# Second attention: the reciprocal and the division of the second image's rows ahead of the slot operations

**Profiler page.** How to read it: one execution, slowest core, us unless ns; L and a number is a source line. 1 busy time by engine, 2 the same in 40 slices (tenths; PEclk the granted TensorE clock), 3 DMA queues, 4 the chain that set the end, 5 groups by cost and what they waited for, 6 DMA issues and landing times. The chain is left out here.

```text
span 1926.7 us, 44918 instructions
## 1 busy us (share of the span) xinstructions
PE 1665.9 (86%) x13213; PEld 1207.3 (63%) x13214; DVE 1179.1 (61%) x4869; ACT 1080.6 (56%) x2574; POOL 1170.1 (61%) x1173
## 2 busy tenths in 40 slices
PE   4999999984268874699999999999994999999996
PEld 2666666663146653366666666666652898998995
DVE  2899888873813002678888888888854333444332
ACT  2666666652335532366776776767741555555553
POOL 2455655531057875126766767767656587878876
PEclk8999999995579886699999999999997999999998
DMA  8999999922014433311111111111112455555553
GB/s 201 236 222 229 223 221 229 229 61 59 7 35 78 67 52 66 94 35 46 54 53 46 57 49 52 52 51 51 43 35 60 66 72 66 68 69 66 71 67 40
DMA packets 257798, 172.42 MB, mean 89 GB/s; under 512 B 25598, under 2 KB 250656, under 8 KB 257632
## 3 DMA queue, kind: packets, MB, share of 16 engines
q1 hardware_dynamic: 206432, 134.16, 28.4%
q0 software_dynamic: 50112, 35.64, 14.0%
q10 hardware_dynamic: 1088, 0.53, 0.1%
HBM read 117.64 MB, written 52.40 MB: 88 GB/s over the span
## 5 line engine op out<-in xcount | busy, mean ns | idle before, releaser
L2388 POOL DMA_INDIRECT out_dram<-r_yw,r_idx x212 | 331.6, 1564 | 94.5 <-issue 47.8
L2270 POOL DMA_INDIRECT rows_scratch<-routed_row,slot_u x256 | 254.2, 993 | 179.2 <-DVE slot_u L2209 116.2
L2453 ACT ACTIVATE r_hT<-r_p_up,r_b1T 128x256 f32<-128x256 f32 x424 | 191.5, 474 | 123.7 <-PE r_p_up L2428 72.6
L1935 ACT ACTIVATE a_probsT<-a_p_sc 98x392 f32<-98x392 f32 x384 | 173.8, 500 | 119.2 <-PE a_p_sc L1692 75.7
L2416 PEld LDWEIGHTS r_p_y<-w_all,r_hT 128*128 128x128 f32 x1696 | 223.3, 192 | 11.3 <-issue 0.3
L2428 PE MATMUL r_p_up<-r_xgT,r_w1e 128*128 128x256 f32 x848 | 221.3, 384 | 10.2 <-DVE r_w1e L2468 9.5
L2416 PE MATMUL r_p_y<-w_all,r_hT 128*128 x1696 | 224.2, 276 | 0.0
L449 PE MATMUL p_embed<-pix,w_pix 96*128 96x392 f32 x512 | 208.4, 514 | 3.5 <-ACT pix L570 3.5
L2040 DVE TENSOR_REDUCE a_negmax<-a_p_max 98x2 bf16<-98x392 f32 x256 | 132.7, 560 | 66.1 <-PE a_p_max L1657 62.9
L2428 PEld LDWEIGHTS r_p_up<-r_xgT,r_w1e 128*128 128x128 f32 x848 | 146.2, 193 | 23.4 <-issue 9.1
L723 POOL TENSOR_SCALAR vare<-mv 98x4 f32<-98x4 f32 x64 | 30.0, 469 | 205.2 <-DVE mv L708 178.2
(11 more groups left out here) (381 smaller groups left out, 4100.7 us busy)
## 6 DMA issues: line engine op xcount, KB each, us to landing
img<-in_x_dram SPq DMA_DIRECT2D x192, 196.0 KB, 4.3
img<-in_x_dram SPq DMA_DIRECT2D x192, 189.0 KB, 4.5
r_xg<-rows_scratch SPq DMA_DIRECT2D x106, 130.0 KB
xn_scratch<-xn SPq DMA_DIRECT2D x32, 196.0 KB
h_scratch<-h SPq DMA_DIRECT2D x32, 196.0 KB
h<-h_scratch SPq DMA_DIRECT2D x32, 196.0 KB
h3b<-h_scratch SPq DMA_DIRECT2D x32, 196.0 KB
out_dram<-h SPq DMA_DIRECT2D x32, 196.0 KB
```

The lines of the kernel that those rows point to most:

```text
L1935: act.activation(probsT[:, u % 2, i, :], p_sc[i % 2][:, 0:2 * PAIR], ACT.Exp).then_inc(exped, 1)
L2270: pool.indirect_dma_start(rows_dram, bass.IndirectOffsetOnAxis(ap=slot_u[:, u % ROWS, c, t:t + 1], axis=0), row[:, u % ROWS, c, t, :], Non ...
L2388: pool.indirect_dma_start(acc_dram, bass.IndirectOffsetOnAxis(ap=idx[:, (k - 3) % 4, t:t + 1], axis=0), yw[:, (k - 3) % 4, t, :], None, co ...
L2453: act.activation(hT[:, (k - 1) % 2, f, :], p_up[f][:, 0:G], ACT.Silu, bias=b1T[:, bass.ds(e * FC + f, 1)]).then_inc(act_h, 1)
```

**Timings so far.**

| | us |
|---|---|
| median of 3 runs | 1921.98 (1918.13 to 1924.01) |
| profiled execution, its own time | 1928.51 |
| span of the profile | 1926.7 |
| 1000 to 1400 us, a stretch of the second attention: PE busy | 396.56 of 400 |
| the same stretch: DVE busy | 341.60 |
| the same stretch: ACT busy | 283.91 |
| the same stretch: POOL busy | 274.26 |

**Task.**

```python
q = (x @ Wq.T).reshape(b, t, h, s)      # 8 heads of 16; k and v alike
q = _layernorm(q, q_gamma, q_beta)      # over the 16 of a head; k alike
scores = jnp.einsum('bqhs,bkhs->bhqk', q, k) * scale   # then the causal mask
attn = jax.nn.softmax(scores, axis=-1)
out = jnp.einsum('bhqk,bkhs->bqhs', attn, v).reshape(b, t, e)
out = out @ Wo.T + bo
...
h = h + out
logits = _layernorm(h) @ Wg + bg
w, idx = jax.lax.top_k(logits, 2)       # each token goes to two of eight experts
w = jax.nn.softmax(w, axis=-1)
```

**Patch.** VectorE's `sums(1)` and `divide(1)` (a reciprocal of 98x16 and a multiplication of 98x256, out of `p_av`) move ahead, from behind the slot operations to between them and the maxima of the same round. One step of `newton` stands between the two.

```diff
                 newton(1)
                 maxes(4, 6, 3)
+                sums(1)
                 newton(1)
+                divide(1)
                 if on[7]:
                     dve.wait_ge(slotted, s_st.base + 5)
                     s_st.mark(dve.tensor_reduce(slot_f[:], oh[:], X, ALU.add))
@@
                     assert s_st.k == N["slotted"], s_st.k
                 newton(1)
                 newton(1)
-                sums(1)
-                divide(1)
                 maxes(6, 8, 3)
                 newton(1)
```

**Forecast.** It took TensorE, VectorE and GpSimd, waiting on each other in one ring, to bound the kernel. 27 x 0.5 = 13.5 us, less 1 us for the first rounds, gives 1922 + 12.5 = 1934.5 us, between 1926 and 1941.

**Effect.** About level: a run takes 0.38% more time than it did.

The kernel became slower: 1927.51 us (median of 37 executions, 1923.01 to 1934.66) against 1921.07 us before (37 executions, 1909.52 to 1931.67). The ratio is 1.0038, 95% interval 1.0028 to 1.0048, or 7.3 us (5.4 to 9.2); the medians themselves differ by 6.4 us. The profiled execution took 1932.05 us, its span is 1930.3 us; the granted TensorE clock was 1.00 from 1000 to 1400 us here too.

The account below looks back on a forecast made before the run.

Parts of the forecast that it names:

- what bounds the stretch: From VectorE's slots to qkn: GpSimd, idle until the slots, runs without pause; TensorE, out of work, waits 0.34 us for qkn.
- the ring: TensorE, VectorE and GpSimd bound the kernel in turn: slots, scatters, qkn, TensorE's products, maxima, next slots; slot delay lengthens the round.
- the size in a round: VectorE's pair costs 0.68 us, an inverse-root step hides 0.1 to 0.2 us; slots, scatters and qkn come about 0.5 us later.
- the wait for o_n: TensorE's 0.32 us wait goes, as o_n is ready some 0.9 us earlier; lost again waiting for maxima, then qkn.
- the term for the rounds outside the ring: The first rounds, with no slots yet, may keep 1 us of the gain at o_n; subtracted from the sum.
- The term for the 27 rounds: Rounds with slots behind them and a qkn ahead: 27 x 0.5 = 13.5 us added.
- the case that half of the delay is taken up by slack further round the ring: Slack elsewhere among the three engines absorbs half the slots' delay, giving 1928 us.
- The rival: TensorE's own stream holds the round; 0.32 us before o_n won in about 27 rounds, 8 us: 1914 us; over 0.3% faster: 0.07.

**Why the time went up by 7 us and not by 13.**

**The main cause.** In the steady rounds the slots of VectorE release GpSimd, which does two scatters and then the multiplication that makes qkn, 4.28 us in all, and TensorE has been waiting for qkn. The reciprocal and the division ahead of the slots made them 0.49 us later, and the round went from 20.28 to 20.82 us. That lateness of the slots is the cause and not the early division was shown from both sides. With the division early but behind the slots a round took 20.25 us and the kernel as long as before (ratio 1.0009, 0.9992 to 1.0025). With the division in its old place and a spare operation of 0.57 us ahead of the slots these were late by the same 0.49 us, a round took 20.76 us and the kernel 0.92% more (0.69 to 1.15%). That run made o_n late as well, but the change made o_n early and the slots as late, and its round is as long; so the late slots are what the two long rounds have in common.

**Right: what bounds the stretch.** The prediction read the ring from three rows: GpSimd idle until the slots, no pause up to qkn (there are 0.30 us between the two scatters, for which the profile names no wait), TensorE waiting 0.34 us for qkn. The idle time and the wait grew, the stretch from the scatters to the end of qkn held at 4.28 us; the wait became 0.83 us where it had said 0.8 or more. One reading was too strong: that TensorE had no work left. Its weight loads waited, but its matmuls were busy for 396.56 of 400 us by the profile, which models their ends; by that, the ring and TensorE's own stream were nearly equal in length.

**Right: the size in a round.** It took 0.68 us for the pair less what an inverse-root step hides, about 0.5 us; the slots came 0.49 us later and the round grew by 0.54 us. Its 27 x 0.5 = 13.5 us stands against 13.3 us measured in the 27 rounds of the two traces. With the division early in those rounds alone the kernel took 1930.13 us against 1916.43 us, 13.7 us more (ratio 1.0072, 1.0045 to 1.0099).

**Right in the end, wrong on the way: the wait for o_n.** The prediction said that the 0.32 us won there would be lost in the waits for the maxima and for qkn. It was worth next to nothing indeed, but it was lost sooner: the next score products then waited 0.32 us for ScalarE's exponentials, and the wait for the maxima stayed at 0.25 us. With the division early but behind the slots the wait for qkn stayed at 0.33 us and the round got 0.03 us shorter.

**Wrong: the term for the rounds outside the ring.** The prediction took 1 us off, for the filling rounds. The gain is larger and was measured by itself: with the division early only in the rounds that have no qkn of a next round behind their slots, the kernel took 1913.38 us against 1916.43 us, 3 us less (ratio 0.9983, 0.9968 to 0.9997, or 0.6 to 6 us). It is not in the filling rounds: from the first qkn to the fifth it was 78.2 us before and 78.4 us in that kernel. The traces put it in the drain. There two rounds together took 34.4 to 34.5 us with the early division (three traces) and 38.1 to 45.8 us with the late one (five traces), of which part goes back in the last stretch; with it the drain took 57.9 us before, 54.6 us after the change and 54.1 us in that kernel. One late trace (the division early in the 27 rounds alone) came as low as 54.9 us, so that the late division costs there in every execution is not shown. In these rounds TensorE is no longer held by qkn. With the late division it stood still for 1.0 to 1.7 us ahead of a score product, for which the profile names no wait, so how the division's place brings this about is not shown, and its granted clock over the two rounds was 0.79 to 1.00 (0.79 and 0.84 in one trace, mostly near 0.9), with the early one 1.00. The two parts add up to 1.0072 x 0.9983 = 1.0055, or 10.6 us; the whole change measured 7.3 us (5.4 to 9.2). The intervals of the parts are wide enough for that. Whether another 3 us has a place of its own stays open. The two traces can't close the balance: from the first qkn to the fifth the changed kernel took 83.0 us, though its program up to there is that of the kernel with 78.4 us, and the first qkn came 10.4 us earlier than before, though nothing ahead of it was changed.

**How near the number came.** The forecast was a rise of 12.5 us and 1934.5 us; measured were a rise of 7.3 us and 1927.51 us, in the lower part of the range. The term for the 27 rounds was right, and the gain outside of them was too small. The prediction also gave 1928 us for the case that half of the delay is taken up by slack further round the ring. That this number nearly came out is chance: there was no such slack, the rounds grew by the whole delay.

**The clock in the drain.** In the kernel before, TensorE was busy for 0.79 of 2.00 us from 1424 to 1426 us at a granted clock of 1.00, and from 1428 to 1430 us the clock was 0.50, the lower of its two levels, 1.2 against 2.4 GHz:

```profile
1424.00:1426.00 2.00, 0.79 (x8) 0.42 (x8) 1.13 (x3) 0.50 (x1) 0.96 (x1) 1.00 0.18 51
1426.00:1428.00 2.00, 1.82 (x29) 1.39 (x24) 1.85 (x10) 0.89 (x2) 0.00 (x0) 0.89 0.11 31
1428.00:1430.00 2.00, 2.00 (x18) 0.62 (x17) 2.00 (x13) 0.00 (x0) 0.84 (x3) 0.50 0.24 69
```

The Trainium skill, "TensorE: Matmul & The Clock Gate", in its part 1 on the clock gate, says that "the default state is throttled, and activity releases the throttle"; these rows agree. So a stall in the drain may cost twice, once as idle time and once by the clock behind it; the two were not measured apart. But the lower clock is not all of it: with the division early in the 27 rounds alone, the first of the two draining rounds ran at 1.00 and still took 20.44 us against 18.65 us in the changed kernel.

**The rival.** That TensorE's own stream holds the round, so that the 0.32 us before o_n would be won in each round and the kernel take 1914 us, is refuted: with the division early but behind the slots that wait was gone and a round took 20.25 us against 20.28, and late slots made the round longer by as much as they were late. With qkn ahead of the two scatters, so that it no longer waits for the slots, both kernels became over 3% slower, since TensorE then stood still for a cause that was not found out; these runs don't tell what the ring is worth.

**What to carry to other kernels.**

Before an operation is moved ahead on an engine, look at what it pushes back: here the pushed operation released a chain over two other engines at whose end TensorE was already waiting, and the 0.49 us came back in every round. A wait that the move removes is worth nothing where another engine's wait stands directly behind it: 0.32 us of waiting for VectorE became 0.32 us of waiting for ScalarE. And price the filling and draining rounds apart from the steady ones, since other waits end last there: here 27 rounds lost 13 us and a few draining ones won some 3 us back.

**What was not expected of the hardware.**

With qkn ahead of the scatters TensorE had no wait for it, and yet a round took 21.6 to 25.4 us in place of 20.3 or 20.8. TensorE stood still around one place of each round, in 41 pieces of up to 1.1 us and 27 us in all from 1000 to 1400 us in the changed kernel with that order, for nothing that the profile names. Matmuls of one group between these stops began 0.7 us apart (0.4 us in the kernel before), as in this stretch of TensorE's timeline:

```profile
1235.49 0.48 PE L1718 MATMUL a_p_q<-wqkvT,a_xnT 128*98 128x384 f32 x1 [0.37 <-issue]
1236.21 0.56 PE L1718 MATMUL a_p_q<-wqkvT,a_xnT 128*98 128x384 f32 x1 [0.24 <-issue]
```

The granted clock over 50 us stretches was 0.93 to 1.00, and 1.00 in the two stretches with stops from 1211 to 1213 and from 1236 to 1238 us. With the wait of 0.35 or 0.83 us for qkn in place there were no such stops in the steady rounds (from 1000 to 1400 us one of 0.3 us in the kernel before, and two in the one with the division early outside of the 27 rounds). What they are was not found out.
